# A decoder layer on eight cores: the rotation table is loaded once into 32 rows and copied to the other 96 by GpSimd

**Trace summary.** One profiled execution on the slowest core, in us unless ns is written; L12 is line 12 of the kernel. 1 busy time (PEld: TensorE's weight loads), 2 busy tenths in 40 slices (PEclk: granted clock), 3 DMA queues, 4 the chain that ended last, 5 costly groups with the idle time before them and its releaser, 6 DMA issues.

```text
span 246.5 us, 6236 instructions; the slowest of 8 cores (240.8 to 246.5 us)
## 1 busy us (share of the span) xinstructions
PE 217.3 (88%) x2480; PEld 165.5 (67%) x2480; DVE 159.0 (64%) x306; ACT 126.1 (51%) x248; POOL 83.8 (34%) x98
## 2 busy tenths in 40 slices
PE   7737597799999699999989999999999999989980
PEld 7326475688878467877777777676776675857750
DVE  3186552567778966631748959769976587646654
ACT  2218254787879855553426445636446442014771
POOL 6053334504464550432045824142880000000550
PEclk9997979999999979999999999999999999999995
DMA  6899978888966760120000000040499800000001
GB/s 165 206 341 164 165 195 269 252 248 248 262 222 215 229 187 17 66 106 0 0 3 3 3 3 0 5 170 4 127 151 155 170 3 3 0 0 0 3 0 43
DMA packets 16764, 27.12 MB, mean 110 GB/s; under 512 B 1664, under 2 KB 12672, under 8 KB 16480
## 3 DMA queue, kind: packets, MB, share of 16 engines
q1 hardware_dynamic: 14528, 22.80, 32.7%
q0 software_dynamic: 1488, 2.88, 7.7%
q10 hardware_dynamic: 720, 1.05, 1.6%
HBM read 21.48 MB, written 6.55 MB: 114 GB/s over the span
## 4 chain that ended last, share of the span: by engine, by line
PE 66%; DMA 16%; DVE 6%; ACT 6%; issue 4%; SPq 1%; DVEq 0%; POOL 0%; ACTq 0%; POOLq 0%
PE ps L863 11%; PE ps L844 11%; DMA scratch_r<-r_sb 9%; PE ps L671 7%; PE ps L655 6%; DMA scratch_q<-q_hl 4%; PE ps L704 4%; DMA qst<-scratch_q 4%; PE ps L892 3%; PE ps L807 3%; PE ps L876 3%; PE ps L718 2%; PE ps L946 2%; PE ps L962 2%; PE ps L593 2%
## 5 line engine op out<-in xcount | busy, mean ns | idle before, releaser
L1187 ACT ACTIVATE probs<-ps 128x1024 f32<-128x1024 f32 x32 | 31.1, 1023 | 25.0 <-PE ps L844 25.0
L519 POOL TENSOR_TENSOR key<-rot_a,rot_b 128x256 f32<-128x256 f32 x16 | 14.2, 888 | 62.8 <-DVE rot_b L1304 62.7
L1434 DVE TENSOR_SCALAR probs<-probs 128x1024 f32<-128x1024 f32 x32 | 25.2, 796 | 15.9 <-ACT probs L1187 15.9
L863 PE MATMUL ps<-probs,val 128*32 128x256 f32 x512 | 30.9, 382 | 0.5 <-DVE probs L1434 0.5
L534 POOL TENSOR_TENSOR k_l<-key,k_h 128x512 fp32r<-128x512 f32 x16 | 21.9, 1370 | 19.6 <-ACT k_h L1070 19.6
L1321 DVE CUSTOM_DVE_ANT_0 sc<-ps,bias 128x512 f32<-128x512 f32 x32 | 21.7, 683 | 9.4 <-PE ps L692 6.1
L1091 ACT ACTIVATE probs<-sc,neg_max 128x512 f32<-128x512 f32 x32 | 23.3, 729 | 5.1 <-PE ps L704 4.3
L844 PE MATMUL ps<-q,k_h 32*128 32x256 f32 x512 | 25.1, 290 | 0.9 <-ACT q L1153 0.7
L844 PEld LDWEIGHTS ps<-q,k_h 32*128 32x128 f32 x512 | 18.9, 185 | 6.5 <-issue 5.3
L704 PE MATMUL ps<-ident,probs 128*128 128x128 f32 x128 | 20.1, 280 | 3.5 <-DVE probs_t L1329 3.3
L389 POOL TENSOR_TENSOR result<-result,part 128x512 f32<-128x512 f32 x6 | 6.9, 1152 | 47.3 <-ACT part L1218 47.3
(11 more groups left out here) (175 smaller groups left out, 470.8 us busy)
## 6 DMA issues: line engine op xcount, KB each, us to landing
scratch_r<-r_sb SPq DMA_DIRECT2D x12, 384.0 KB, 3.7
bias<-scratch_r SPq DMA_DIRECT2D x8, 384.0 KB, 4.0
bias<-scratch_r SPq DMA_DIRECT2D x8, 256.0 KB, 5.1
kst<-k_hl SPq DMA_DIRECT2D x12, 128.0 KB, 7.3
moe_up<-in_upT POOLq DMA_DIRECT2D x4, 352.0 KB, 9.0
ctx_in<-in_ctx SPq DMA_DIRECT2D x4, 256.0 KB, 11.1
stage<-in_xWkv SPq DMA_DIRECT2D x2, 512.0 KB, 10.9
trig<-in_trig SPq DMA_DIRECT2D x2, 512.0 KB, 9.3
```

Source lines behind the costliest of these rows:

```text
L863: mm = pe.matmul(ps[h * XR:(h + 1) * XR, XO_BANK, part * NQ:(part + 1) * NQ], val[:, 2 * j + kk_, o:o + XR], probs_2[:, (2 * d + h // 2) % ...
L1187: act.activation(probs_2[:, b % PROBS], ps[:, 2 * a:2 * a + 2, :], ACT.Exp, scale=XD ** -0.5).then_inc(exp2_done, 1)
L1434: dve.tensor_scalar(probs_2[:, b % PROBS], probs_2[:, b % PROBS], CLIP_HI, CLIP_LO, ALU.min, ALU.max).then_inc(clip_done, 1)
```

**Starting point.**

| | us |
|---|---|
| median of 3 runs | 247.81 |
| the profiled execution, its own time | 248.28 |
| its span in the profile, slowest core | 246.5 |
| TensorE busy | 217.3 (88%) |
| VectorE busy | 159.0 (64%) |
| ScalarE busy | 126.1 (51%) |
| GpSimd busy | 83.8 (34%) |
| the DMA engines' share from 20 to 35 us | 0.91 to 1.07 |
| rate of the DMA engines from 20 to 35 us | 160 to 232 GB/s |

**Reference program.**

```python
def apply_rope(x, cos, sin):
    d2 = x.shape[-1] // 2
    x1, x2 = (x[..., :d2], x[..., d2:])
    return jnp.concatenate([x1 * cos - x2 * sin, x2 * cos + x1 * sin], axis=-1)
# cross attention: 16 heads of 64, keys from 1024 context tokens
kv = ctx @ Wkv
k, v = jnp.split(kv, 2, axis=-1)
k = apply_rope(k, cos[None, None], sin[None, None])   # cos, sin: (1024, 32)
attn = jnp.clip(jnp.einsum('bhnd,bhsd->bhns', q, k) * scale, -11.0, 11.0)
# the whole layer: the context's keys and values need nothing of the first block
x = _layernorm(x + self_attention_with_relative_positions(x))
x = _layernorm(x + cross_attention(x, ctx))
x = _layernorm(x + mixture_of_experts(x))
```

**Change tried.** The host no longer repeats the table four times. One DMA brings all four quarters into rows 0 to 31 (256 KB), in the place of the first of two DMAs of 512 KB each; the second, which stood behind the copies of the self-attention's keys, is gone. GpSimd copies each quarter to rows 32 to 63, 64 to 95 and 96 to 127, three copies of 32 rows x 512 numbers a quarter, each waiting for the one before. Quarter 0 is copied ahead of the split of the key weights, quarter 1 behind it, quarters 2 and 3 behind `low_key(0)`. `rotate` waits for the three copies of its quarter.

```diff
@@ sync
-        sp.dma_start(trig[:, 0:2], io["trig"][:, 0:2]).then_inc(trig_in, 16)
+        sp.dma_start(trig[0:XR], io["trig"]).then_inc(trig_in, 16)
...
-        sp.dma_start(trig[:, 2:4], io["trig"][:, 2:4]).then_inc(trig_in, 16)
@@ gpsimd
+        def spread_trig(quarter):
+
+            pool.wait_ge(trig_in, 16)
+            for h in range(1, XG):
+                pool.wait_ge(trig_done, (XG - 1) * quarter + h - 1)
+                pool.tensor_copy(trig[h * XR:(h + 1) * XR, quarter], trig[0:XR, quarter]).then_inc(trig_done, 1)
+
+        pool.wait_ge(rel_done, 1)
+        spread_trig(0)
+        pool.wait_ge(trig_done, XG - 1)
         split_keys_weights(0)
+        pool.wait_ge(wlok_done, 1)
+        spread_trig(1)
+        pool.wait_ge(trig_done, 2 * (XG - 1))
...
         low_key(0)
+        pool.wait_ge(klo_done, 1)
+        spread_trig(2)
+        spread_trig(3)
+        pool.wait_ge(trig_done, 4 * (XG - 1))
         for i in range(2, 6):
             keys(i)
             low_key(i - 1)
@@ vector, rotate(i)
-            dve.wait_ge(trig_in, 16 * (quarter // 2 + 1))
+            dve.wait_ge(trig_in, 16)
+            dve.wait_ge(trig_done, (XG - 1) * (quarter + 1))
@@ host
-        "trig": np.tile(np.stack(turned, axis=2), (XG, 1, 1, 1)),
+        "trig": np.stack(turned, axis=2),
```

More of the change, by code:

```diff
@@ L263, in decoder_layer @@
         "ident_done q_zero consts o_clear tails_zero moe_zero eps_done")
+    trig_done = m.sem("trig_done")
     k_mm, q_mm, v_mm, k_hi, k_lo, q_hi, q_lo, v_done, qscr_out, k_in, q_in = m.sems(
```

**After the run.** Slower: a run takes 1.3% more time than it did.

The changed kernel takes 251.91 us, median of 4 runs (251.14 to 252.08). The kernel before, in the same session, took 248.81 us, median of 4. The ratio is 1.0127, 95% interval 1.008 to 1.0174: slower by 1.3%, about 3.1 us. In some executions the cores of one die ran at a lower granted clock and the kernel took longer; the ratios here, and the medians of the experiments, leave those out. The profiled execution took 251.14 us; its slowest core, core 6, spans 249.1 us.

What follows compares the result with a forecast made beforehand. Up to about 50 us, waits between engines in program order were taken to set the pace, not GpSimd. Start 0 to +0.5 us, quarter 2's stall 3.1 us less a few tenths; sum +2.8 us, giving 250.6 us, range 248.0 to 252.6.

Steps and rivals of the forecast that it cites:

- the start: Quarter 0's copies delay the key-weight split by 3.9 us; TensorE's idle gap hides nearly all: 0 to +0.5 us.
- the stall of quarter 2: Quarter 2's copies end near 48.7 us, VectorE wants them at 45.60: it stalls 3.1 us before the fourth score operation.
- the gap: TensorE's 3.04 us idle before 28.80 us, waiting for the queries' DMA; said to hide nearly all of quarter 0's delay.
- The lighter queue: Fewer bytes in the table's loads: half the bytes may land about 1 us sooner, a gain the gap uses up.
- The other side: Queries land over 1 us earlier, the stage behind moves up, later DMA waits absorb the stall: 247.0 us, not slower.

**Why the prediction was right in its time, and wrong in the two terms behind it.**

**Main cause.** The loss of 1.3% (251.91 against 248.81 us) comes from where the copies stand in GpSimd's order, above all from those of quarter 0, which stand ahead of the split of the key weights (`split_keys_weights(0)`). With these three copies alone moved behind the split, the ratio to the kernel before fell from 1.0127 to 1.0037. With those of quarters 2 and 3 moved too, ahead of the remainder of the first key piece (`low_key(0)`), the same twelve copies and the same load gave 1.0019 (0.9988 to 1.0049). The lighter load without any copies gave 0.9994 (0.9948 to 1.0039).

**The time.** Forecast were 250.6 us, 248.0 to 252.6, and slower as the likeliest outcome. That held. But the sum was 0 to 0.5 us for the start and 2.8 us for the stall of quarter 2. The runs give about 2 us for the start, about 0.5 to 1 us for the stall, and some 0.5 to 1 us that stay with both moved. The first term was too small, the second too large, and the two errors nearly cancelled: that the total came out is in part luck.

**Quarter 2, the stall on VectorE (2.8 us forecast).** The mechanism is as forecast: the copies stand behind the remainder of piece 0, VectorE wants the quarter before that, and the fourth score operation of the self-attention and the exponential behind it wait. VectorE stood still 3.4 us (median of the cores), and from the third score operation to the fourth the delay went from 2.1 to 5.45 us. Of this 1.6 us had come back by the eighth. With these copies alone moved into GpSimd's gap the stall was gone, and the kernel was still at 1.0104 (1.0032 to 1.0177), 0.2% below the changed one; with quarter 0 out of the way the same move took it from 1.0037 to 1.0019, 0.2% again. The span of a core, mean of all cores and runs, fell by 1.1 and 0.8 us. The prediction had said that the lost time comes back only if later waits have slack, and took only a few tenths off: they gave back more. A likely place is the stores of the relative products to scratch memory. ScalarE waited 2.00 us a core for them with the stall removed and 0.51 us with it, but also 1.54 us before the change, so this is a reading and not shown.

**Quarter 0, the start (0 to 0.5 us forecast, about 2 us measured).** This is the step that failed. The forecast had the split start 3.9 us later (2.9 in the median of the cores), TensorE's first key piece with it, and counted on the 3.04 us in which TensorE then waits for the queries to hide it. Moving quarter 0 alone behind the split took the ratio from 1.0127 to 1.0037, 2.2 us; with quarters 2 and 3 already moved it went from 1.0104 to 1.0019, 2.1 us. What the forecast had wrong is the path, more than the gap:

1. The gap is in front of the first relative product, and that product did stay nearly in place: 26.80 us before, 27.29 after (medians of the cores). The 3.04 us were those of one core, the slowest; over the cores the gap was 0.31 to 3.04 us, median 1.5, and the queries also landed earlier.
2. The delay passes the gap on another way. Behind TensorE's first key piece (2.3 us late) hangs the first rotation on VectorE (1.8 us late), behind it GpSimd's sum, and behind that, in GpSimd's order, the low part of the second context quarter (`c_lo`, 1.9 us late), for which TensorE's second key piece waits. Six of the eight cores waited there before the change (0.34 to 1.66 us), so there was no slack on them; after it all eight waited, 0.92 to 2.10 us, and the second rotation came 2.3 us late.
3. TensorE lost clock behind its pauses. The late split made it stand idle in front of the first key piece (0.5 to 3.7 us, none on any core before), and the wait for `c_lo` grew. One of the two pieces then ran at the lower clock on four of the eight cores: the first on core 0, the second on three others. On core 6 the second piece's matmuls took 0.41 us each instead of 0.28, and the last of the twelve started 2.48 us after the first instead of 1.39. Over 20 to 40 us the granted clock lies below full speed by 2.0 us' worth before, 3.6 in the changed kernel, 2.8 with quarters 2 and 3 moved, 2.3 with quarter 0 moved and 2.1 with both moved (sum over the four stretches of 5 us of 1 less the granted clock, times 5, mean of the cores).

**The lighter queue (about 1 us forecast, used up by the gap).** In the median of the cores the load landed at 20.87 us against 22.73 before, 1.9 us sooner. Measured alone, the lighter load brought the queries' first product 1.3 us forward and the end 0.3 us; the time did not change. That the gain would be small was right.

The other side, that an earlier start would absorb the stall and give 247.0 us, did not come about: the start was later, not earlier.

What stays open: with both moves the first score operation is still 1.0 us late in the median of the cores, and the mean span of a core 1.0 us longer (244.7 against 243.7 us), though 0.19% of the time lie within its interval. The copies of quarter 1, which fill GpSimd's gap in front of its first key sum, are the likely reason and were not moved. Why the delay of the start was absorbed less than the stall was not isolated.

**What to carry to other kernels.**

An engine with well over half of its time idle is still a queue in program order: work put on it costs nothing only in a gap that ends before the next thing that somebody waits for. Find, for each block that is added, the instruction behind it and its reader, and follow a delay through all readers until a wait with slack is seen, not just to the first one. A gap read on the slowest core is that core's; look whether the others have it. And a stall that is removed in front of another wait brings only the difference.

**What the runs showed of the hardware that was not expected.**

VectorE's own split of the value weights (128x1024) took 1.21 to 1.22 us on all eight cores before. In the changed kernel it took 1.21 to 3.14 us, on six of eight cores over 1.3. On core 0, timeline of both engines after:

```profile
24.13 2.34 POOL L491 TENSOR_TENSOR w_lo<-stage,w_hi 128x1024 fp32r<-128x1024 f32 x1
24.41 3.14 DVE L1288 TENSOR_TENSOR w_lo<-stage,w_hi 128x1024 fp32r<-128x1024 f32 x1
26.53 2.82 POOL L516 COPY trig<-trig 32x512 f32<-32x512 f32 x3
...
29.68 0.69 DVE L1321 TENSOR_TENSOR rot_a<-ps,trig 128x512 f32<-128x512 f32 x1 [2.13 <-PE ps L672]
```

The same core before:

```profile
20.70 2.36 POOL L491 TENSOR_TENSOR w_lo<-stage,w_hi 128x1024 fp32r<-128x1024 f32 x1 [3.00 <-ACT w_hi L1031]
...
25.30 1.22 DVE L1271 TENSOR_TENSOR w_lo<-stage,w_hi 128x1024 fp32r<-128x1024 f32 x1
```

GpSimd's split ends at 26.47 us and VectorE's 1.08 us later, at 27.55: VectorE's instruction, issued second, made hardly any way until the other was done. Before the change the two never met. The other direction shows too. On each of the eight cores exactly one copy took 1.48 to 1.56 us instead of the usual 0.61; it started while VectorE's split was running, and it ended 0.46 to 0.47 us behind that split. In the three experiments that keep the copies one copy of each core ended 0.46 to 0.48 us behind that split as well (it took 1.39 to 1.72 us); on one of these 24 cores it started 0.03 us ahead of the split by the profile's record, on the others behind its start. This agrees with the Trainium skill, "SBUF — State Buffer", section "Who interferes with whom": a VectorE instruction with two inputs in SBUF and a GpSimd one that reads SBUF contend for a shared port, and the second to issue is held until the first is done. So a delay on GpSimd also moves its work onto VectorE's. Here that cost the first rotation little: on six of the eight cores it waited for TensorE's first key piece 0.2 to 2.1 us beyond the end of VectorE's split (2.13 us in the row above). With quarters 2 and 3 alone moved, where the split was just as late, VectorE's took 1.26 to 2.96 us; with quarter 0 moved 1.21 to 1.50.
